# A convolution, attention and experts block: order of work at the last image, a longer first tile table, and expert results in one pass over two PSUM banks

### What is the reference?

```python
x = x + _L0_conv_ref(_gn(x), L0_conv_W1, L0_conv_b1)          # DCT blocks 3x3, gelu between
t = _to_tokens(x)
t = t + _L1_attn_ref(_ln_t(t), ...)                           # per image: v, gate, q, k from silu products
#   sim = einsum('bid,bjd->bij', q, k) / seq_len;  A = square(relu(sim))
#   V = einsum('bij,bjd->bid', A, v) * gate;       out = einsum('bih,dh->bid', V, W_out) + b_out + x
t = t + _L1_ffn_ref(_ln_t(t), ...)
#   topk_vals, topk_idx = top_k(xf @ Wr.T, 2);     routing_weights = softmax(topk_vals)
#   expert e: gelu(xf @ Wi[e].T + bi[e]) @ Wo[e].T + bo[e]   (192 -> 768 -> 192)
#   out = sum over the two experts of routing weight * expert result
```

### What was edited?

At the last image VectorE does the gated product ahead of tile 0's low weights, which now follow the token scales. The first table holds seven tiles; the long tables are counted and listed in expert steps 2 and 3, and stored in step 4. VectorE multiplies the expert's bias by the routing weights ahead of the result, and then takes the result out of PSUM in one operation a half tile (product with the routing weight plus the weighted bias). Results alternate between banks 6 and 7. GpSimd's copy of the row numbers, for which the scatter waited, becomes a copy of one element that the scatter does not wait for; the scatter reads the row numbers that VectorE wrote. On TensorE the output product of the last tile but one comes ahead of the last tile's input product.

```diff
-FIRST_TILES = 5
+FIRST_TILES = 7
...
-        y_id = sb("y_id", [P, 2, 2], i32)
-        no_offset = sb("no_offset", [P, 2], i32)
+        weighted_b_o = sb("weighted_b_o", [P, 2, D])
+        gate = sb("gate", [1, 3], i32)
...
-        ps_y = ps[:, 7, 0:2 * D].rearrange("p (t c) -> p t c", c=D)
+        ps_y = ps[:, 6:8, 0:2 * D].rearrange("p b (t c) -> p b t c", c=D)
...
             def add_rows(j, odd, nth):
 
                 n = rows_of(j)
+                wait(pool, gate_open[odd], nth - 1)
                 pool.wait_ge(y_done[odd], nth)
                 wait(pool, added, added_before(j))
-                pool.tensor_tensor(y_id[:, odd, 0:n], y_row[:, odd, 0:n], no_offset[:, 0:n],
-                                   ALU.add).then_inc(id_done[odd], 1)
-                wait_alone(pool, id_done[odd], nth, ld_const)
+                pool.tensor_tensor(gate[:, 1 + odd:2 + odd], gate[:, 0:1], gate[:, 0:1], ALU.add
+                                   ).then_inc(gate_open[odd], 1)
                 for t in range(n):
                     pool.indirect_dma_start(
-                        out=out, out_offset=bass.IndirectOffsetOnAxis(ap=y_id[:, odd, t:t + 1], axis=0),
+                        out=out, out_offset=bass.IndirectOffsetOnAxis(ap=y_row[:, odd, t:t + 1], axis=0),
                         in_=y_sb[:, odd, t, :], in_offset=None, compute_op=ALU.add).then_inc(added, 16)
...
                 if last_image(i):
-                    weights_low(0, 0)
                     rows_low(0, 0)
                 if not absent(i):
                     dve.wait_ge(gate_done, i + 1)
...
                     scale_tokens(r)
                 if last_image(i):
+                    weights_low(0, 0)
                     rows_low(1, 1)
                     weights_low(1, 1)
...
                     list_tiles(list_first[:, :], TWO, 1)
                     after_pairs(single_first[:, :], list_first[:, :], PAIRS)
+                if isinstance(j, int) and j == 3:
                     count_tiles(list_at[:, :], single_first[:, :], 0, 0, P)
                     list_tiles(single_first[:, :], P, 2)
-                if isinstance(j, int) and j == 3:
+                if isinstance(j, int) and j == 4:
                     dve.wait_ge(table_ps, 2)
                     store_table(1, FIRST_TILES, PAIRS, FIRST_TILES)
                     store_table(2, PAIRS, MOE_TILES, 0)
...
                     e = dve.value_load(tile_expert[0:1, ds(p, 1)], min_val=0, max_val=EXPERTS - 1)
+                    weights = [meta[:, ds(p, 1), t, 1:2].bitcast(f32).rearrange("p a b -> p (a b)") for t in range(n)]
+                    wait(dve, y_read, p)
+                    for t in range(n):
+                        last = dve.tensor_scalar(weighted_b_o[:, t, :].unsqueeze(1), b_o_sb[:, ds(e, 1), :], weights[t],
+                                                 None, ALU.mult)
+                    last.then_inc(weighted_done, 1)
+                    wait_alone(dve, weighted_done, p + 1, ld_const)
                     dve.wait_ge(y_ps, p + 1)
                     wait(dve, added, added_before(p - 1))
-                    here = y_sb[:, 1 - odd, 0:n, :]
-                    dve.tensor_tensor(here, ps_y[:, 0:n, :], b_o_sb[:, ds(e, 1), :].broadcast_to((P, n, D)),
-                                      ALU.add).then_inc(y_read, 1)
-                    dve.tensor_copy(y_row[:, 1 - odd, 0:n].unsqueeze(1), meta[:, ds(p, 1), 0:n, 0])
-                    dve.wait_ge(y_read, p + 1)
                     for t in range(n):
-                        w = meta[:, ds(p, 1), t, 1:2].bitcast(f32)
-                        last = dve.tensor_scalar(y_sb[:, 1 - odd, t, :], y_sb[:, 1 - odd, t, :],
-                                                 w.rearrange("p a b -> p (a b)"), None, ALU.mult)
-                    last.then_inc(y_done[1 - odd], 1)
+                        last = dve.scalar_tensor_tensor(y_sb[:, 1 - odd, t, :], ps_y[:, 1 - odd, t, :], weights[t],
+                                                        weighted_b_o[:, t, :], ALU.mult, ALU.add)
+                    last.then_inc(y_read, 1)
+                    dve.tensor_copy(y_row[:, 1 - odd, 0:n].unsqueeze(1), meta[:, ds(p, 1), 0:n, 0]
+                                    ).then_inc(y_done[1 - odd], 1)
...
+            def last_tile(j):
+
+                return isinstance(j, int) and j == MOE_TILES - 1
...
-                wait(pe, y_read, p)
+                wait(pe, y_read, p - 1)
                 for t in range(rows_of(p)):
                     for f in range(FCHUNKS):
-                        last = mm(ps_y[:, t, :], hT[:, odd, f, t * P:(t + 1) * P], w_o_sb[:, ds(e, 1), f, :],
+                        last = mm(ps_y[:, odd, t, :], hT[:, odd, f, t * P:(t + 1) * P], w_o_sb[:, ds(e, 1), f, :],
                                   f == 0, f == FCHUNKS - 1)
...
                     turn_tile(2, 0)
+                    pe.wait_ge(out_read, r + 1)
                     output_product(0, 0, e)
...
-                if isinstance(j, int) and j == 3:
+                if isinstance(j, int) and j == 2:
+                    pe.wait_ge(prefix_read, IMAGES)
+                if isinstance(j, int) and j == 4:
                     turn_table((1, 2))
-                if isinstance(j, int) and j == FIRST_TILES:
+                if isinstance(j, int) and j == FIRST_TILES - 2:
                     pe.wait_ge(tiles_done, 6)
-                if not absent(j - 1, MOE_TILES):
+                if not absent(j - 1, MOE_TILES) and not last_tile(j):
                     output_product(j - 1, 1 - odd, e)
+                if last_tile(j + 1):
+                    output_product(j, odd, None)
```

More of the change, by code:

```diff
@@ L400, in build @@
             sem(n) for n in ("ld_hid", "ld_prep", "wide_done", "prep_ps", "prep_done"))
-        ld_wi, id_done = sem("ld_wi"), [sem(f"id_done_{n}") for n in ("even", "odd")]
+        ld_wi, weighted_done = sem("ld_wi"), sem("weighted_done")
+        gate_open = [sem(f"gate_open_{n}") for n in ("even", "odd")]
         we_hi_done, we_done = sem("we_hi_done"), sem("we_done")
@@ L568, in _ @@
             for j in range(2, FIRST_TILES):
-                if j == FIRST_TILES - 1:
+                if j == 4:
                     store(IMAGES - 1)
                 load_next(j, j % 2)
-            pad_lists(sp, range(EXPERTS // 2), padded)
+                if j == 4:
+                    pad_lists(sp, range(EXPERTS // 2), padded)
             sp.wait_ge(tiles_done, 6)
@@ L610, in set_up_lists @@
                 chain.link(pool.memset(pad_rows[:, :], 0.0))
-                chain.link(pool.memset(no_offset[:, :], 0))
+                chain.link(pool.memset(gate[:, :], 0))
                 chain.link(pool.memset(minus_half[:, :], -0.5))
@@ L779, in weights_high @@
             def weights_high(j, odd):
-                if isinstance(j, int) and j == FIRST_TILES:
+                if isinstance(j, int) and j == FIRST_TILES - 1:
                     act.wait_ge(tiles_done, 6)
@@ L1304, in moe_step @@
                     e = dve.value_load(tile_expert[0:1, ds(p, 1)], min_val=0, max_val=EXPERTS - 1)
+                    weights = [meta[:, ds(p, 1), t, 1:2].bitcast(f32).rearrange("p a b -> p (a b)") for t in range(n)]
[5 more added lines that the diff above has]
+                    wait_alone(dve, weighted_done, p + 1, ld_const)
                     dve.wait_ge(y_ps, p + 1)
                     wait(dve, added, added_before(p - 1))
-                    here = y_sb[:, 1 - odd, 0:n, :]
-                    dve.tensor_tensor(here, ps_y[:, 0:n, :], b_o_sb[:, ds(e, 1), :].broadcast_to((P, n, D)),
-                                      ALU.add).then_inc(y_read, 1)
-                    dve.tensor_copy(y_row[:, 1 - odd, 0:n].unsqueeze(1), meta[:, ds(p, 1), 0:n, 0])
-                    dve.wait_ge(y_read, p + 1)
-                    for t in range(n):
-                        w = meta[:, ds(p, 1), t, 1:2].bitcast(f32)
-                        last = dve.tensor_scalar(y_sb[:, 1 - odd, t, :], y_sb[:, 1 - odd, t, :],
-                                                 w.rearrange("p a b -> p (a b)"), None, ALU.mult)
-                    last.then_inc(y_done[1 - odd], 1)
-            pipeline(dve, moe_step, **MOE, skip=2)
+                    for t in range(n):
+                        last = dve.scalar_tensor_tensor(y_sb[:, 1 - odd, t, :], ps_y[:, 1 - odd, t, :], weights[t],
[3 more added lines that the diff above has]
+                                    ).then_inc(y_done[1 - odd], 1)
+            pipeline(dve, moe_step, **MOE, skip=4)
         @block.tensor
@@ L1459, in input_product @@
                 for f in range(FCHUNKS):
-                    if f == 3 and not absent(j - 1, MOE_TILES):
+                    if f == 3 and not absent(j - 1, MOE_TILES) and not last_tile(j):
                         e = pe.value_load(tile_expert[0:1, ds(j - 1, 1)], min_val=0, max_val=EXPERTS - 1)
```

### What does the profiler show before the change?

The page is one execution under the profiler, slowest core; times in us unless marked ns, Lnnn a source line. Parts: engine busy times, 40 slices in busy tenths (PEclk is TensorE's granted clock), DMA queues, the critical chain, the costliest instruction groups (busy, mean ns, idle before and its releaser), DMA issues.

```text
span 612.3 us, 14343 instructions
## 1 busy us (share of the span) xinstructions
PE 578.3 (94%) x3844; PEld 544.6 (89%) x3845; DVE 394.4 (64%) x1516; ACT 332.1 (54%) x722; POOL 266.4 (44%) x314
## 2 busy tenths in 40 slices
PE   3999999898999999999898999999999999999992
PEld 2899888887888888888797999999999999999992
DVE  4568888757777767778876555555555555555650
ACT  1433233465666676666673555555555555556650
POOL 3313322103656565565565444444444444444432
PEclk9979999998999999999998999999999999999997
DMA  8980000310111111112224333333333333333221
GB/s 241 412 332 1 0 0 2 126 49 33 60 52 65 39 68 48 59 59 79 66 87 85 50 45 50 52 48 50 52 51 48 50 52 52 45 39 40 41 27 20
DMA packets 31832, 42.45 MB, mean 69 GB/s; under 512 B 4596, under 2 KB 27797, under 8 KB 31670
## 3 DMA queue, kind: packets, MB, share of 16 engines
q0 software_dynamic: 13488, 13.74, 14.4%
q1 hardware_dynamic: 18196, 28.16, 14.1%
q10 hardware_dynamic: 114, 0.15, 0.1%
HBM read 24.46 MB, written 17.57 MB: 69 GB/s over the span
## 4 chain that ended last, share of the span: by engine, by line
PE 71%; DVE 10%; DMA 7%; issue 6%; POOL 2%; DVEq 2%; ACT 1%; POOLq 0%; SPq 0%; ACTq 0%
PE ps L1326 68%; DMA out_rows<-const,y_id 6%; PE ps L1330 2%; PE ps L1331 2%; DMA X<-in_x 1%; DVEq L988 1%; POOL xn L639 1%; DVE newton L969 1%; POOL y_id L688 1%; DVE gsq L1005 1%; DVE mom L990 0%; DVE newton L1000 0%; DVE newton L1010 0%; DVE newton L994 0%; DVE newton L1009 0%
## 5 line engine op out<-in xcount | busy, mean ns | idle before, releaser
L806 ACT ACTIVATE hT<-ps,b_i_sb 128x256 f32<-128x256 f32 (+1 forms) x240 | 94.5, 448 | 114.3 <-PE ps L1326 114.2
L1326 PE MATMUL ps<-w_o_sb,hT 128*128 x852 | 146.9, 329 | 0.9 <-DVE const L1308 0.9
L1326 PEld LDWEIGHTS ps<-w_o_sb,hT 128*128 128x128 f32 x852 | 139.1, 192 | 1.5 <-issue 1.5
L692 POOL DMA_INDIRECT out_rows<-const,y_id x71 | 115.7, 1630 | 41.9 <-POOL y_id L688 29.4
L1326 PE MATMUL ps<-n_hi,we_hi 128*128 128x256 f32 (+1 forms) x468 | 124.7, 289 | 0.0
L1326 PE MATMUL ps<-n_hi,we_lo 128*128 128x256 f32 (+1 forms) x468 | 92.9, 280 | 0.0
L1211 DVE TENSOR_TENSOR we_lo<-we_all,we_hi 128x768 fp32r<-128x768 f32 x80 | 75.3, 982 | 23.1 <-issue 23.0
L1326 PEld LDWEIGHTS ps<-n_hi,we_hi 128*128 128x128 f32 x468 | 88.9, 190 | 0.0
L1326 PEld LDWEIGHTS ps<-n_hi,we_lo 128*128 128x128 f32 x468 | 71.6, 189 | 0.0
L1326 PE MATMUL ps<-nA_lo,we_hi 128*128 128x256 f32 (+1 forms) x234 | 65.6, 280 | 0.0
L787 ACT ACTIVATE we_hi<-we_all 128x768 fp32r x80 | 63.5, 849 | 3.4 <-DVE tile_expert L1149 2.6
(11 more groups left out here) (238 smaller groups left out, 1154.1 us busy)
## 6 DMA issues: line engine op xcount, KB each, us to landing
we_all<-in_w_i SPq DMA_DIRECT2D x8, 768.0 KB, 13.7
conv_only<-lists SPq DMA_DIRECT2D x31, 194.0 KB, 2.8
w_o_sb<-in_w_o SPq DMA_DIRECT2D x8, 576.0 KB, 17.9
out_rows<-X SPq DMA_DIRECT2D x16, 192.0 KB
X<-in_x SPq DMA_DIRECT2D x1, 1536.0 KB, 11.7
out_rows<-const,y_id POOLq DMA_INDIRECT x71, 3.6
conv_only<-lists SPq DMA_DIRECT2D x9, 97.0 KB, 2.3
we_all<-in_w_hid SPq DMA_DIRECT2D x1, 776.0 KB, 8.0
```

What stands on the lines that cost most here:

```text
L692: pool.indirect_dma_start(out=out, out_offset=bass.IndirectOffsetOnAxis(ap=y_id[:, odd, t:t + 1], axis=0), in_=y_sb[:, odd, t, :], in_offs ...
L806: last = act.activation(hT[:, odd, f, 0:n].unsqueeze(1), ps_h[:, b, c, 0:n].unsqueeze(1), ACT.Gelu, bias=b_i_sb[:, ds(e * FCHUNKS + f, 1)])
L1326: return pe.matmul(dst, lhsT, rhs, start=start, stop=stop)
```

### How fast was the old version?

| | before |
|---|---|
| median of 3 runs | 611.28 us (608.33 to 616.86) |
| profiled execution, its own time / span | 614.02 us / 612.3 us |
| PE busy | 578.3 us (94%) |
| PE weight load busy | 544.6 us (89%) |
| DVE busy | 394.4 us (64%) |
| ACT busy | 332.1 us (54%) |
| POOL busy | 266.4 us (44%) |
| mean granted TensorE clock | 0.981 |

### What happened to the run time?

Change in run time: -0.99%.

The changed kernel takes 605.41 us (median of 17 runs, 602.81 to 609.01) against 611.28 us (17 runs, 608.33 to 616.86): the ratio is 0.9901, with a 95% interval of 0.9877 to 0.9925. That is a gain of 1.0%, or some 6 us.

The account below looks back on a forecast made before the run. From the last image on the expert stage was taken as bound by TensorE, with time only in its stops and the tail. Gains of 4.3, 0.6 and 2.0 us, about 6.9 from 611.3, gave 604.5 us, between 599.5 and 609.5.

Parts of the forecast that it names:

- the wait at the last image: TensorE's 2.62 us stop ahead of the last image's output projection: projection some 2 us earlier with the order turned, 0.6 us net.
- the wait for the tables: TensorE's 2.66 us stop at 327.67 for VectorE's long tables: two steps take away stop and slow output product, 4.3 us.
- the tail: After TensorE's last product: earlier results, shorter passes and the index copy off the chain of scatters gain 2.0 us.
- the few tenths: Turns between the table wait and the output product behind it: a few tenths of a us, named within the 4.3 us.
- the slow product: Output product behind the table wait, 5.71 us where later 4.07: splitting the table work takes away its 1.6 us.
- The second PSUM bank: Results alternate between two banks: claimed only to take away a sub-microsecond wait.
- The steady steps: Expert steps with TensorE at 9 tenths or more: work taken off VectorE or GpSimd there is worth nothing.
- the extra bias multiplication: On VectorE, with its semaphore: a quarter microsecond in some 35 steps, about 613 us with gains kept; slower: 0.04.

### Why was the prediction right?

605.41 us were measured where 604.5 us were predicted, 5.9 us of gain where the sum had 6.9. The three gains came where they were expected. Counted in the traces from the start of the last image's attention product, the wait at the last image gave 0.7 us, the wait for the tables 3.6 us and the tail 1.6 us, in place of 0.6, 4.3 and 2.0. The predicted sum is thus 1.0 us too large, on the table wait and the tail; that the predicted time lies within 1 us of the measured one is no finer agreement than that.

*The main cause is the table work.* Before, VectorE counted and listed both long tables in one expert step, TensorE waited 2.66 us for it, and the output product behind the wait took 5.71 us instead of 4.07. With the work cut in two the wait is 0.67 us and the product takes 4.07 us, and TensorE is 3.6 us ahead. Done alone in the kernel before, the table part brought TensorE's last output product 4.0 us closer to the last image (607.34 us measured, beside 610.5 us of the kernel before); with the two tables in one step again, in the changed kernel, the wait was back with 2.93 us (607.85 us). The longer first table by itself did not help there; by the code it makes room for the split, and no run has the split without it.

*The size was taken a little too large*, 4.3 us, because the prediction removed the whole wait: 2.66 and 1.64 us make 4.3 already, and the few tenths that it names for turning the tables are not in the sum. 0.67 us of the wait stays: the step with the first long table still keeps VectorE longer than TensorE needs for a tile, the more so since TensorE now comes to it 0.7 us earlier. With the old order at the last image the wait there was only 0.32 us.

*One reason was incomplete.* The prediction took the slow product for a consequence of the wait before it. That wait is not enough: with the tables in one step again, in the changed kernel, a stop of 2.93 us was followed by a product at full clock (4.07 us). With the table part alone in the kernel before, the stop of 2.62 us at the last image was not followed by a slow product either. With the old order at the last image and the tables in one step both put back into the changed kernel (608.24 us), the product took 5.75 us, at a mean clock of 0.62 over 4.5 us. With the new order, the tables in one step and their turning right behind the wait, as before (607.58 us), it was at full clock, so the turning is not the cause. The 1.6 to 1.7 us of the slow product were therefore won by shortening either stop. (That the length of the first stop decides it is argued: with the old order the wait for the tables also begins 0.7 us later behind the attention product.) In that last kernel TensorE's last output product was 2.15 us closer to the last image than before, though the wait for the tables was no shorter (2.92 us). The sum held because taking away the wait for the tables is enough by itself; that the shorter first stop would have won the slow product as well, the prediction did not see.

*The order at the last image* gives 0.7 us, close to the 0.6 predicted, and not the 2.0 us by which the projection starts earlier: tile 0's first product then waits 1.06 us for the low weights, which moved behind the gated product. In the changed kernel even this is half given back: with the old order put back the last output product was only 0.36 us later. The 3.34 us that the prediction read for the low weights is not what they cost elsewhere: behind the gated product they took 1.83 us, and with the old order put back 3.34 us again. They ended 7.1 us behind the start of the attention product, as predicted (300.7 less 293.63), with a pass 1.5 us shorter than the one read, so the agreement on their end is in part luck.

*The tail* was taken for 2.0 us and gave 1.6. It is a chain of scatters, the last two of which wait for the one before: their starts are 4.3 us apart after (586.83, 591.14, 595.49), and the last two were 4.6 us apart before (600.85, 605.45). Putting the last tile's input product ahead of the other tile's output product again cost 0.95 us, although TensorE then ended 1.07 us earlier. The rest, some 0.7 us, goes by the traces to the shorter gap ahead of each scatter (0.47 us instead of 0.76) and the single pass over the results; that part was not put back on the chip, so it is read and not shown. The second PSUM bank took away the 0.90 us for which TensorE waited ahead of the last output product, but with the new order TensorE waits 0.90 us for the gelu there instead, so its own end gains nothing by it. The Trainium skill, DMA: Bandwidth & Descriptors, section Rules for kernel authors, states why such a chain has to wait: an accumulating DMA reads its destination and writes it later, and nothing holds the bytes in between, so another one on the same bytes has to wait for the earlier one's semaphore. Every kernel here keeps that wait; no run shows what happens without it.

*The steady steps* were said to be worth nothing, and are: from tile 4 on, TensorE's lead over the kernel before stays at 4.3 to 4.4 us until the last tile. So the extra bias multiplication, which the prediction feared might cost a quarter of a microsecond in each step, cost TensorE nothing there.

### What carries over to other kernels?

In a kernel whose main engine is busy 94% of the time, look at its few stops, sum them, and look at what the clock does behind them; here the rest of the work on other engines was worth nothing where it touched neither such a stop nor the tail. An operation that is moved to shorten a stop is worth what is left of it behind the next stop, not what its own start shows: the projection started 2.0 us earlier, tile 0's output product 0.7 us, the last output product 0.36 us. Before the order is changed, it is worth asking whether the operation that holds the stop takes as long elsewhere: here it took 3.34 us in the one place and 1.83 us in the other. At the end of a kernel the order of the last products should serve the chain that runs longest after them, here the scatters, even if the main engine itself ends later: 1.07 us later on TensorE, 0.95 us earlier at the end.

### What did the runs show of the hardware?

TensorE's granted clock fell to a mean of 0.62 over 4.5 us (323.5 to 328.0) behind a second stop of 2.95 us, when a stop of 2.61 us lay ahead of a projection that started 28.5 us before the second stop ended; from 324 to 326 it was 0.50, which is the lower of its two levels, 1.2 and 2.4 GHz. It stayed at 1.00 behind a stop of 2.93 us that had only 0.58 us and 1.07 us ahead of it, and behind the stop of 2.62 us at the last image where no long second one followed. Between the two stops TensorE ran at full clock (1.00). So what TensorE did well ahead of a stop can matter to the clock behind it; what exactly decides it is not settled by these runs. The Trainium skill, TensorE: Matmul & The Clock Gate, Part 1, has the two levels too, and says that the low one is the default which activity releases; from the last image on the rows agree with that as far as they go, since the clock came back while TensorE was at work on the slow product.

The second thing is smaller: GpSimd's scatter begins 0.47 us after a small operation on the same engine that it doesn't wait for, and 0.76 us after one whose result it waits for, on all three of the last scatters of either kernel.
